# Loads queued behind x's first half, and a new order at the last shared half and the last visit of an AdaLN mixture-of-experts kernel

## The edit

On the queues, the second half of x and all that follows it on SyncE's queue wait until the first half has landed. A is loaded on ScalarE's queue right behind W; both loads of B are issued by ScalarE after the first half of x has landed. A and B have separate semaphores and are transposed separately, B after the second half of x and ahead of the first adapter product. One warm-up product fewer is made. At the last shared chunk the gate products of both halves stand ahead of the down product of the chunk before; SiLU of that chunk has a buffer of its own (`short_silu`); `tabulate` stands between the two passes of the down product of chunk SF - 1; `number_picks` stands beside `choose_picks`. ScalarE weighs its two shared rows behind the second tile's copies, and VectorE two of its six behind the first visit's work. At the end the first combine of one tile stands ahead of the last visit's down product, with its low part made earlier.

```diff
-    WARM = 8
+    WARM = 7
...
-            sb("ahead_short", [P, RING - 4, KD, P], at=early)
+            sb("ahead_short", [P, RING - 12, KD, P], at=early)
+            short_silu = sb("short_silu", [P, 2, HALF], at=early)
+            sb("behind_short", [P, 4, KD, P], at=early)
...
-        inner = silu
+        inner = short_silu
...
-        wT_ps, abT_ps = gate_ps[0], gate_ps[1]
+        wT_ps, aT_ps, bT_ps = gate_ps[0], gate_ps[1], gate_ps[0]
...
 # SyncE
+                if t:
+                    sp.wait_ge(x_in[0], 16)
                 sp.dma_start(x_sb[:, tiles, :], x_tok[:, tiles, :]).then_inc(x_in[t], 16)
-                if t == 0:
-                    sp.dma_start(cond_a_sb[:], cond_a.rearrange("a r d -> (a r) d")).then_inc(cond_ab_in, 16)
-                    load_cond_b(sp, 1)
...
 # ScalarE
             act.dma_start(cond_w_sb[:], cond_w.rearrange("(k p) d -> p k d", p=P)).then_inc(cond_w_in, 16)
-            load_cond_b(act, 0)
+            act.dma_start(cond_a_sb[:], cond_a.rearrange("a r d -> (a r) d")).then_inc(cond_a_in, 16)
             act.dma_start(router_sb[:], router_w).then_inc(router_in, 16)
...
+            act.wait_ge(x_in[0], 16)
+            for k in range(KD):
+                load_cond_b(act, k)
...
             x_high(1)
+            act.wait_ge(bT_ready, 1)
+            nc.scalar.activation(condT_hi[:, KD:2 * KD, :].rearrange("p b c -> p (b c)"), bT_ps[:, 0:D],
+                                 ACT.Copy).then_inc(b_hi_done, 1)
...
-                if n >= NH:
+                if n >= NH and f < SF:
                     act.wait_ge(down_done, n - (NH - 1))
-                nc.scalar.activation(silu[0:rows, t, :], gate_ps[t][0:rows, :], ACT.Silu).then_inc(silu_done, 1)
+                dst = silu if f < SF else short_silu
+                nc.scalar.activation(dst[0:rows, t, :], gate_ps[t][0:rows, :], ACT.Silu).then_inc(silu_done, 1)
...
+                if f == SF:
+                    act.wait_ge(down_done, n - (NH - 1))
...
-            weigh_second()
             keep_tile(1)
             copy_hg(1)
+            weigh_second()
...
 # VectorE
-                       (SF, 1): [choose_picks]}
+                       (SF, 1): [number_picks, choose_picks]}
...
-                      (2, 1): [place_pairs], (4, 1): [reach_slots], (SF, 0): [number_picks]}
+                      (2, 1): [place_pairs], (4, 1): [reach_slots]}
...
             weigh_first(0, range(TPH))
-            weigh_first(1, range(TPH + 2, NT))
...
             inner_seg(0)
             pair_down(0)
+            weigh_first(1, range(TPH + 2, NT))
...
+                if v == SEGS - 1:
+                    low_late(0)
...
 # TensorE
+            def transpose_b():
+
+                pe.wait_ge(cond_b_in, 16 * KD)
+                pe.wait_ge(w_lo_done, 1)
+                for o in range(KD):
+                    mm = nc.tensor.transpose(bT_ps[:, o * P:(o + 1) * P],
+                                             cond_b_sb[:, o, :, :].rearrange("p a r -> p (a r)"), ident[:])
+                mm.then_inc(bT_ready, 1)
...
             transpose_x(1)
+            transpose_b()
             adapter_in(0)
...
+                if short:
+                    gate_up(f, 1, slot_of(f), short)
                 down(f - 1, 1, slot_of(f - 1), first=f == 1)
                 if f == 2:
                     pe.wait_ge(count_copied, 1)
-                gate_up(f, 1, slot_of(f), short)
                 if not short:
-                    down(f, 0, slot_of(f))
-                if f == SF - 1:
-                    tabulate()
+                    gate_up(f, 1, slot_of(f), short)
+                    down(f, 0, slot_of(f), between=tabulate if f == SF - 1 else None)
...
             transpose_inner(SEGS - 1)
+            combine(0, 0)
             down_seg(SEGS - 1)
             for h in range(NH):
-                for i in range(TILES - EARLY):
+                for i in range(1 - h, TILES - EARLY):
                     combine(i, h)
```

More of the change, by code:

```diff
@@ L282, in adaln_moe_ffn @@
         cond_w_in = sem("cond_w_in")
-        cond_ab_in = sem("cond_ab_in")
+        cond_a_in = sem("cond_a_in")
+        cond_b_in = sem("cond_b_in")
         router_in = sem("router_in")
@@ L291, in adaln_moe_ffn @@
         wT_ready = sem("wT_ready")
-        abT_ready = sem("abT_ready")
+        aT_ready = sem("aT_ready")
+        bT_ready = sem("bT_ready")
         routerT_ready = sem("routerT_ready")
@@ L296, in adaln_moe_ffn @@
         w_lo_done = sem("w_lo_done")
-        ab_hi_done = sem("ab_hi_done")
-        ab_lo_done = sem("ab_lo_done")
+        a_hi_done = sem("a_hi_done")
+        a_lo_done = sem("a_lo_done")
+        b_hi_done = sem("b_hi_done")
+        b_lo_done = sem("b_lo_done")
         x_hi_done = sem("x_hi_done")
@@ L428, in load_cond_b @@
             engine.dma_start(cond_b_sb[:, k, :, :],
-                             cond_b[:, k * P:(k + 1) * P, :].rearrange("a p r -> p a r")).then_inc(cond_ab_in, 16)
+                             cond_b[:, k * P:(k + 1) * P, :].rearrange("a p r -> p a r")).then_inc(cond_b_in, 16)
         block = ctx.enter_context(nc.Block())
@@ L629, in _ @@
                                  ACT.Copy).then_inc(w_hi_done, 1)
-            act.wait_ge(abT_ready, 1)
-            nc.scalar.activation(condT_hi[:, 0:4, :].rearrange("p b c -> p (b c)"), abT_ps[:, :],
-                                 ACT.Copy).then_inc(ab_hi_done, 1)
+            act.wait_ge(aT_ready, 1)
+            nc.scalar.activation(condT_hi[:, 0:KD, :].rearrange("p b c -> p (b c)"), aT_ps[:, 0:D],
+                                 ACT.Copy).then_inc(a_hi_done, 1)
             x_high(1)
+            act.wait_ge(bT_ready, 1)
+            nc.scalar.activation(condT_hi[:, KD:2 * KD, :].rearrange("p b c -> p (b c)"), bT_ps[:, 0:D],
+                                 ACT.Copy).then_inc(b_hi_done, 1)
             act.wait_ge(gates_w_done, 3)
@@ L859, in cond_low @@
                 dve.wait_ge(high, 1)
-                nc.vector.tensor_tensor(condT_lo[:, blocks, :].rearrange("p b c -> p (b c)"), ps[:, :],
+                nc.vector.tensor_tensor(condT_lo[:, blocks, :].rearrange("p b c -> p (b c)"), ps,
                                         condT_hi[:, blocks, :].rearrange("p b c -> p (b c)").bitcast(F32),
                                         ALU.subtract).then_inc(low, 1)
-            cond_low(slice(4, 8), wT_ps, w_hi_done, w_lo_done)
-            cond_low(slice(0, 4), abT_ps, ab_hi_done, ab_lo_done)
+            cond_low(slice(2 * KD, 4 * KD), wT_ps[:, :], w_hi_done, w_lo_done)
+            cond_low(slice(0, KD), aT_ps[:, 0:D], a_hi_done, a_lo_done)
             dve.wait_ge(routerT_ready, 1)
@@ L895, in _ @@
                     ALU.mult).then_inc(xa_done, 1)
+                if t == 0:
+                    cond_low(slice(KD, 2 * KD), bT_ps[:, 0:D], b_hi_done, b_lo_done)
                 dve.wait_ge(xa_hi_done, t + 1)
@@ L930, in multiply @@
                 if f == SF:
-                    nc.vector.tensor_tensor(inner[0:SR, t, :], gate_ps[t][SR:2 * SR, :], silu[0:SR, t, :],
+                    nc.vector.tensor_tensor(inner[0:SR, t, :], gate_ps[t][SR:2 * SR, :], short_silu[0:SR, t, :],
                                             ALU.mult).then_inc(inner_done, 1)
@@ L1201, in _ @@
             low_innerT(SEGS - 1)
-            for i in range(TILES - EARLY - 2):
+            for i in range(1, TILES - EARLY - 2):
                 low_late(i)
@@ L1270, in _ @@
             mm.then_inc(wT_ready, 1)
-            pe.wait_ge(cond_ab_in, 16 * (1 + KD))
+            pe.wait_ge(cond_a_in, 16)
             for k in range(KD):
[L1273 to L1277, removed]
+                mm = nc.tensor.transpose(aT_ps[:, k * P:(k + 1) * P], cond_a_sb[:, k * P:(k + 1) * P], ident[:])
+            mm.then_inc(aT_ready, 1)
+            def transpose_b():
[5 more added lines that the diff above has]
+                mm.then_inc(bT_ready, 1)
             def transpose_router():
@@ L1300, in adapter_in @@
                 a_x = [(*a_block(k), xT_hi[:, k, cols], xT_lo[:, k, cols]) for k in range(KD)]
-                pe.wait_ge(ab_hi_done, 1)
+                pe.wait_ge(a_hi_done, 1)
                 pe.wait_ge(x_hi_done, (t + 1) * KD)
@@ L1307, in adapter_in @@
                 product(xa_ps[t][:, :], a_x, ("hi lo",), first=False, last=False)
-                pe.wait_ge(ab_lo_done, 1)
+                pe.wait_ge(a_lo_done, 1)
                 product(xa_ps[t][:, :], a_x, ("lo hi",), first=False).then_inc(xa_ready, 1)
@@ L1327, in adapter_out @@
                 pe.wait_ge(xa_hi_done, t + 1)
+                pe.wait_ge(b_hi_done, 1)
+                pe.wait_ge(b_lo_done, 1)
                 for o in range(KD):
@@ L1398, in gate_up, with down @@
                 product(up_ps[t][:, :], operands(1)).then_inc(up_ready, 1)
-            def down(f, t, s, first=False):
+            def down(f, t, s, first=False, between=None):
                 n = unit_of(f, t)
@@ L1411, in down @@
```

(2 more changed lines are left out.)

## The program it belongs to

```python
# _L0_cond_ref: x (32, 32, 256), W (256, 256), A (8, 16, 256), Bm (8, 256, 16)
H = jnp.einsum('btd,od->bto', x, W)
xa = jnp.einsum('btd,brd->btr', x, A[adapter_idx])
delta = jnp.einsum('btr,bor->bto', xa, Bm[adapter_idx])
h = H + delta * scalings[adapter_idx][:, None, None]
# _L0_ffn_ref: E = 16, K = 4, I_MOE = 176, I_SH = 704, N = 1024 rows of h
probs = softmax(h @ router_w.T)
top_vals, top_idx = top_k(probs, 4)
top_vals = top_vals / max(top_vals.sum(-1), 1e-9)
comb = zeros((N, 16)).at[arange(N)[:, None], top_idx].add(top_vals)
y = einsum('eni,eih->enh', silu(einsum('nh,ehi->eni', h, w_gate)) * einsum('nh,ehi->eni', h, w_up), w_down)
routed = einsum('enh,ne->nh', y, comb)
shared = silu(h @ sh_gate) * (h @ sh_up) @ sh_down
out = x + routed + sigmoid(h @ sh_gate_w) * shared
```

## Where the time went without the edit

| what | value |
|---|---|
| median of 3 runs | 199.76 us (199.38 to 200.1) |
| the profiled execution | 199.5 us, span 197.6 us |
| TensorE matmul busy | 187.6 us, 95% |
| VectorE busy | 134.0 us, 68% |
| ScalarE busy | 104.8 us, 53% |
| GpSimd busy | 92.0 us, 47% |
| mean TensorE clock granted | 0.998 |
| DMA traffic, first two slices of 4.94 us | 143 and 237 GB/s |

### One profiled run, no edit

How to read it: one execution, slowest core, us unless ns; L and a number is a source line. 1 busy time by engine, 2 the same in 40 slices (tenths; PEclk the granted TensorE clock), 3 DMA queues, 4 the chain that set the end, 5 groups by cost and what they waited for, 6 DMA issues and landing times.

```text
span 197.6 us, 4013 instructions
## 1 busy us (share of the span) xinstructions
PE 187.6 (95%) x1107; PEld 151.7 (77%) x1107; DVE 134.0 (68%) x402; ACT 104.8 (53%) x270; POOL 92.0 (47%) x117
## 2 busy tenths in 40 slices
PE   6799999999999998999999999999999999998990
PEld 6577779988888885677787778877777877776980
DVE  0468234587899888788788585665669656658774
ACT  2437677635736345877787755555553545443000
POOL 6000411152440057988898937777656635430000
PEclk9999999999999999999999999999999999999999
DMA  5999999999999917466534943454432221127982
GB/s 143 237 379 328 339 329 294 240 202 209 342 80 327 349 45 216 150 202 195 152 86 80 193 132 107 134 157 164 137 134 83 80 81 53 58 81 255 379 324 109
DMA packets 30736, 37.48 MB, mean 190 GB/s; under 512 B 4713, under 2 KB 26106, under 8 KB 30458
## 3 DMA queue, kind: packets, MB, share of 16 engines
q1 hardware_dynamic: 26210, 27.89, 49.2%
q0 software_dynamic: 3024, 8.98, 15.6%
q10 hardware_dynamic: 1480, 0.34, 0.8%
HBM read 23.04 MB, written 9.98 MB: 167 GB/s over the span
## 4 chain that ended last, share of the span: by engine, by line
PE 55%; POOL 14%; DMA 12%; issue 11%; DVE 2%; SPq 2%; ACT 2%; DVEq 0%; POOLq 0%; ACTq 0%
POOL picks L581 12%; PE gate_ps L1520 12%; PE gate_ps L1246 9%; PE up_ps L1246 8%; PE acc L1560 6%; DMA pick_sb<-picks 5%; PE acc L1246 4%; DMA cond_b_sb<-in_L_cond_Bm_dram 3%; DMA picks<-y,slot_dest 3%; PE acc L1408 2%; PE acc L1414 2%; PE acc L1410 2%; PE up_ps L1496 2%; POOL rows L570 1%; SPq L495 1%
## 5 line engine op out<-in xcount | busy, mean ns | idle before, releaser
L1520 PE MATMUL gate_ps<-routed_gu,hg 128*128 x188 | 63.5, 460 | 0.5 <-ACT hg L744 0.4
L570 POOL DMA_INDIRECT rows<-h_rows,slot_token x32 | 32.3, 1011 | 18.9 <-DVE slot_token L1018 11.4
L1520 PEld LDWEIGHTS gate_ps<-routed_gu,hg 128*128 128x128 f32 x188 | 32.2, 190 | 10.9 <-issue 0.9
L581 POOL DMA_INDIRECT picks<-y,slot_dest x28 | 28.6, 1021 | 22.1 <-DVE y L1155 20.0
L804 ACT ACTIVATE r_silu<-gate_ps 128x176 f32<-128x176 f32 x47 | 14.9, 316 | 28.0 <-PE gate_ps L1520 27.9
L1155 DVE SCALAR_TENSOR_TENSOR y<-acc,weights,y 128x256 f32 x47 | 22.6, 480 | 10.3 <-PE acc L1560 4.1
L1113 DVE TENSOR_TENSOR r_inner<-gate_ps,r_silu 128x112 f32<-128x112 f32 x47 | 12.8, 273 | 19.0 <-ACT r_silu L804 18.8
L543 POOL TENSOR_TENSOR shared_gu_lo<-shared_gu,gu_hi 128x256 fp32r<-128x256 f32 x10 | 7.1, 736 | 32.7 <-ACT gu_hi L640 32.7
L744 ACT ACTIVATE hg<-hs 128x256 f32 x47 | 19.4, 412 | 4.7 <-ACT hs L725 2.0
L1123 DVE TENSOR_TENSOR innerT_lo<-acc,innerT_hi 128x256 fp32r<-128x256 f32 x47 | 19.5, 415 | 0.0
L811 ACT ACTIVATE innerT_hi<-acc 128x256 fp32r<-128x256 f32 x47 | 18.1, 385 | 1.1 <-PE acc L1531 1.1
(11 more groups left out here) (222 smaller groups left out, 427.1 us busy)
## 6 DMA issues: line engine op xcount, KB each, us to landing
picks<-zeros SPq DMA_DIRECT2D x1, 4096.0 KB, 19.9
pick_sb<-picks SPq DMA_DIRECT2D x7, 512.0 KB, 6.8
routed_gu<-in_L_ffn_w_gate_dram SPq DMA_DIRECT2D x8, 352.0 KB, 5.4
routed_gu<-in_L_ffn_w_up_dram SPq DMA_DIRECT2D x8, 352.0 KB, 6.8
down_short<-in_L_ffn_w_down_dram SPq DMA_DIRECT2D x2, 1024.0 KB, 18.1
y<-zeros SPq DMA_DIRECT2D x2, 1024.0 KB, 5.4
down_w<-in_L_ffn_w_down_dram SPq DMA_DIRECT2D x1, 1792.0 KB, 14.2
y<-zeros SPq DMA_DIRECT2D x12, 128.0 KB
```

The costliest lines, as they stand in the source:

```text
L570: nc.gpsimd.indirect_dma_start(rows[:, t % ROWS, :], None, h_rows, bass.IndirectOffsetOnAxis(ap=slot_token[:, t:t + 1], axis=0)).then_inc( ...
L581: nc.gpsimd.indirect_dma_start(picks, bass.IndirectOffsetOnAxis(ap=slot_dest[:, t:t + 1], axis=0), y[:, t % RING, :], None).then_inc(sent[ ...
L1520: mm = nc.tensor.matmul(rgu_ps[b][:, 0:2 * I], hg[:, b, k, :], routed_gu[:, bass.ds(expert[v], 1), k, :].rearrange("p o c -> p (o c)"), st ...
```

## A guess before measuring

TensorE, busy 95% of the span, was taken to pace the kernel. 0.9 us saved less 0.5 lost at the beginning gave 0.4 us gained: 199.3 us, range 197.9 to 200.6.

## Measured

The kernel now needs 0.55% more time.

The changed kernel took 200.85 us in the median of 20 runs (199.91 to 202.04), against 199.78 us (20 runs) of the kernel before on the same chips: the ratio is 1.0055, 95% interval 1.0039 to 1.0070. It became slower by half a per cent, where 0.2% faster was forecast. The profiled execution took 201.44 us, the fourth longest of the 20, with a span of 199.6 us against 197.6.

What follows compares the result with a forecast made beforehand.

Steps and rivals of the forecast that it cites:

- a way to the slower side: Beginning: B or the indices land 2 us late before in-order TensorE, outweighing the later gain: 200.7 us; chance of slower 0.19.
- The tail behind the reads of the picks is set by those transfers, so nothing changes there: End: reads of the picks start at 177.84 us after the last scatter; their transfers set the tail behind them.
- The table load comes behind the wait for x, and 0.5 us are lost at the beginning: Beginning: ScalarE's 1.28 us table load follows x's wait, rounding starts near 7.1 instead of 6.43; 0.5 us lost with B's lateness.
- the wait of 0.98 us for B: Beginning: this wait goes, but little is kept; the first product ends where it did.
- B lands near 11 to 12 us, and TensorE wants it earlier: Beginning: B, issued near 5 us instead of 1.3, lands after TensorE wants it, before the adapter product begun at 11.30.
- 0.9 us are saved at the last shared half, and they reach the end: Last shared half to segment 1: waits of 0.67 and 0.44 us shortened, gathers 0.5 us earlier; 0.9 us saved in all.
- Moving one combine forward buys nothing: Tail: one combine and one low part moved forward gain nothing, since the transfers of the picks set the tail.

Runs made afterwards that it cites:

- later order alone: Kernel before with only the changes at the last shared half, first visits and last visit, keeping its own beginning with eight warm-up products: 199.28 us, ratio 0.9981.

## Afterwards

### Why the prediction was wrong

**The main cause.** The forecast was a gain of 0.4 us, 0.9 saved at the last shared half less 0.5 lost at the beginning; the change cost 1.07 us. The loss has two sources, one of them not in the prediction at all. SyncE issues two transfers fewer, which moves a fetch of instructions from 190 to 192 us in among the last stores. With two unread loads given back to SyncE's queue and nothing else altered, the changed kernel took 200.13 us instead of 200.85, a ratio of 1.0018 to the kernel before instead of 1.0055: about 0.7 us. And the beginning, where most loads are queued behind the landing of x's first half, costs more than forecast. With it mended as well (table load forward, one more warm-up product, B transposed behind the adapter product) the ratio was 0.9978: about 0.8 us more, for the three repairs together. The later order alone gave 0.9981, so a gain of about 0.4 us. The three terms, 0.7 and 0.8 lost and 0.4 won, make the measured 1.07. From the intervals of the ratios, 0.15 to 0.31% to either side, the 0.7 is known to some 0.5 us, the 0.8 to some 0.7 and the 0.4 to some 0.4; the loss to the fetch is clear of the noise, that of the beginning only just. The 0.8 rests on the medians alone: the one profile of each of the two kernels does not show it, with spans of 198.0 us before and 198.1 after the beginning was mended. With the loads put back in the old order, which also gives SyncE its two transfers back, the changed kernel took 199.83 us, 1.0002, which agrees.

The prediction named a way to the slower side, with B or the indices 2 us late in front of TensorE, and put 200.7 us on it. The measured 200.85 is near that by luck: in the changed kernel TensorE waited for neither.

**The tail behind the reads of the picks is set by those transfers, so nothing changes there.** This step failed, and nothing in the prediction allowed for it. In the changed kernel and its three variants that had the new order of loads without the two unread ones, a packet of instructions lay among the last stores, one DMA engine ended late (23 GB/s, a sixteenth of the full rate), and the kernel ended 2.7 to 2.9 us after the last store's issue; in the kernel before and the four variants that had the old loads or the two unread ones, the packet lay at 190 to 192 us and the end followed after 2.2 to 2.3 us. That the fetch follows what SyncE issues is shown by giving two transfers back. That it is SyncE's own program that is fetched is inferred: the packet comes behind the second of SyncE's four last stores in those five kernels and behind the fourth in these four, two stores later with two transfers fewer. The Trainium skill, "Runtime: NRT & Kernel Launch", section "Instruction fetch mechanics", says that a sequencer fetches its next block of instructions through a DMA queue of its own and that this is "mostly hidden". Here it was hidden in the middle of the kernel and cost half a microsecond among the last stores.

**The table load comes behind the wait for x, and 0.5 us are lost at the beginning.** The mechanism was right and the size was not. The table load ran at 6.34 us instead of 3.70 and the rounding of x began at 7.63 (forecast 7.1, with x landing near 4.9; it landed at 5.2) instead of 6.43. The Trainium skill, "ScalarE: Activation LUTs", section "What ACT_TABLE_LOAD costs", gives about 1283 ns for the load itself; every load in these traces took 1.28 us. The first product of W, which was to end where it did, began 0.61 us late: the wait of 0.98 us for B went as forecast, but TensorE now idles for 1.88 us, and in the profiled execution its granted clock then fell to 0.50 (1.2 GHz) until nearly 13 us, so that pairs of products took 1.04 us instead of 0.63. This is not in every execution: with the two unread loads TensorE idled for 2.25 us and the clock stayed at 1.00. Without the fall the first adapter product began at 12.17 us, 0.87 late; with it at 13.62, 2.32 late. The fall is not the main cause: four of the 20 executions have a mean granted clock of 0.984 to 0.986, as the profiled one has, and took 201.6 us in the median; the other sixteen, at 0.991 and above, took 200.70, still 0.9 above the kernel before. (The clock also falls at the end of every profile, where TensorE has nothing left to do; with that alone the lowest mean of a profile is 0.992.) Nor is it what the two unread loads take away: their executions above 0.99 took 200.00. The term forecast at 0.5 us measured about 0.8 us of the kernel's time.

**B lands near 11 to 12 us, and TensorE wants it earlier.** Right, and seen only once the other wait was gone: with the table load forward and a longer warm-up, TensorE was through with x by 11 us and stood for 1.16 us until B came at 12.13. The two waits run side by side, and the longer one hides the other. That, and the fetch, which stayed among the last stores, is why taking the table load away bought little: 1.0035 with the table load forward, 1.0039 with the warm-up too. The adapter product began at 12.03 and 12.32.

**0.9 us are saved at the last shared half, and they reach the end.** The size was about right, and the path to the end failed. From the adapter's second step to the first product of visit 1 the eight kernels with the new order (the changed one and its variants) gain 0.8 to 1.4 us on the kernel before; at the last visit 0.1 to 0.65 us of that is left, and none of the eight begins its last visit ahead of the kernel before. In the changed kernel that step was 2.33 us late and visit 1 only 0.92: 1.4 us saved. By visit 5 it was 1.29 us late, and from visit 17 on 1.70. The first loss is in the change itself: two of VectorE's weighing steps (0.86 us) now stand in front of visit 1's inner product, which began at 82.70, just behind them. That they are its cause was read from the trace and not tried alone. The second loss is behind a wait of about 2 us on VectorE near visit 16 which every profile has (1.81 us before, 2.16 after); why it ends where it does stays open. A saving at an in-order engine is kept only as far as the others have it too: GpSimd's first gather came forward by 0.5 us and the next ones by 0.8 to 1.1, not 1.4. With the later order alone 1.0 us was saved and 0.3 was left at the last visit, which began 0.20 us late, as late indices had cost 0.5 at the adapter.

**Moving one combine forward buys nothing.** No run tried it alone, and it stays open. From the start of the last visit's product to the end of the span 21.6 us passed in the kernel before. With the new tail and the fetch out of its way it was 21.2 us with the old loads and with the later order alone, but 21.8 with the two unread loads and 22.1 with the beginning repaired too. Most of that spread lies ahead of the last stores: they were issued 18.1 to 19.0 us after the last visit's start in the eight kernels that share this tail, 18.5 in the kernel before, and no run shows why.

### What to carry to other kernels

When two waits end at nearly the same place, taking one away shows the other: put a number on every landing that an in-order engine needs there, and expect a repair to pay only down to the next one. An engine that both issues transfers and computes pays for each wait in its queue with all that stands behind it, its first table load too; a tiny operation ahead of the wait moved that load from 6.34 to 3.55 us here. What is saved in front of one engine is worth what the next engines have of it: follow it visit by visit to the end before it is counted. After a change in the number of transfers, look at the last stores for packets of instructions before a difference at the end is put down to the change's own work.

### What the runs showed of the hardware that was not expected

- One packet of 0.01 MB of instructions among the last stores went with an end of the kernel about 0.5 us later, an issue of the last two stores 0.18 us longer (1.12 us in the four kernels that had it, 0.93 or 0.94 in the five others), and one sixteenth of the DMA rate left behind the rest. Two unread loads earlier on SyncE's queue took all three away.
- The granted clock fell to 0.50 behind 1.88 us of idle in one profile of this beginning and stayed at 1.00 behind 2.25 us in another.
- The eight first transposes of x took 1.09, 1.13, 1.35, 1.47, 1.54 or 1.97 us, with seven and with eight warm-up products ahead of them, while the rows give a granted clock of 1.00 for that stretch in each. The longest, 1.97, came with seven, behind 0.36 and 0.91 us of idle, but seven also gave 1.09 behind 0.34. What decides it, the profiles do not show.
